# Expert index lists formed three experts ahead instead of two, and a plain row write for the first routed expert

### What does this kernel compute?

```python
def _L0_ffn_ref(x, Wr, W1, b1, W2, b2):
    ...
    scores = jax.nn.softmax(xt @ Wr, axis=-1)
    G, idx = jax.lax.top_k(scores.T, k)
    X_in = xt[idx]
    h = jax.nn.gelu(jnp.einsum('ekd,edh->ekh', X_in, W1) + b1[:, None, :], approximate=False)
    X_e = jnp.einsum('ekh,ehd->ekd', h, W2) + b2[:, None, :]
    contrib = (G[..., None] * X_e).reshape(E * k, D)
    out = jnp.zeros((N, D), dtype=x.dtype).at[idx.reshape(-1)].add(contrib)
    return out.reshape(B, S, D)
```

### What does the change do?

The index lists are formed three experts ahead of their use in place of two (`LISTS = 3`); the gathers keep their distance (`AHEAD = 2`). The one-hot matrix of the third routed expert (rx = 2) is built before the loop. Its list product now stands between the two halves (h = 0 and h = 1) of the first expert's `first`, and the list of rx = 3 stands after the second half, where that of rx = 2 stood. The scatters of the first routed expert write their rows without the add; `d_acc` holds zeros at that point.

```diff
@@ -1182,6 +1182,7 @@
     AHEAD = 2
+    LISTS = 3
...
@@ -1287,9 +1288,13 @@
             for k in range(NS):
                 if k % 4 == 0:
                     pool.wait_ge(y_rdy, 2 * rx + k // 4 + 1)
-                nc.gpsimd.indirect_dma_start(out=g.d_acc, out_offset=bass.IndirectOffsetOnAxis(ap=idx[:, rx + 1, k:k + 1], axis=0),
-                                             in_=Y[rx % 2][:, k, :], in_offset=None,
-                                             compute_op=ALU.add).then_inc(scat, 16)
+                place = bass.IndirectOffsetOnAxis(ap=idx[:, rx + 1, k:k + 1], axis=0)
+                if rx == 0:
+                    put = nc.gpsimd.indirect_dma_start(out=g.d_acc, out_offset=place, in_=Y[0][:, k, :], in_offset=None)
+                else:
+                    put = nc.gpsimd.indirect_dma_start(out=g.d_acc, out_offset=place, in_=Y[rx % 2][:, k, :], in_offset=None,
+                                                       compute_op=ALU.add)
+                put.then_inc(scat, 16)
...
@@ -1397,6 +1402,7 @@
         for rx in range(AHEAD):
             onehot(rx)
             index(rx)
+        onehot(AHEAD)
...
@@ -1416,9 +1422,11 @@
             if e:
-                if rx + AHEAD < NR:
-                    onehot(rx + AHEAD)
-                    index(rx + AHEAD)
+                if rx == 0:
+                    index(AHEAD)
+                if rx + LISTS < NR:
+                    onehot(rx + LISTS)
+                    index(rx + LISTS)
...
@@ -1455,8 +1463,8 @@
             if rx >= AHEAD:
                 pe.wait_ge(wT_cp, 1)
-            if rx > AHEAD:
-                pe.wait_ge(gg_cp, rx - AHEAD)
+            if rx > LISTS:
+                pe.wait_ge(gg_cp, rx - LISTS)
...
@@ -1524,7 +1532,7 @@
         def gates(b):
-            pe.wait_ge(l_free, min(b + AHEAD + 1, NR))
+            pe.wait_ge(l_free, min(b + LISTS + 1, NR))
...
@@ -1574,8 +1582,10 @@
                     first(it, h, c)
-            if e and e - 1 + AHEAD < NR:
-                lists(e - 1 + AHEAD)
+                if e == 1 and h == 0:
+                    lists(AHEAD)
+            if e and e - 1 + LISTS < NR:
+                lists(e - 1 + LISTS)
```

### What does the profiler show before the change?

The page is one execution under the profiler, slowest core; times in us unless marked ns, Lnnn a source line. Parts: engine busy times, 40 slices in busy tenths (PEclk is TensorE's granted clock), DMA queues, the critical chain, the costliest instruction groups (busy, mean ns, idle before and its releaser), DMA issues.

```text
span 956.4 us, 16301 instructions
## 1 busy us (share of the span) xinstructions
PE 798.6 (84%) x5862; PEld 386.6 (40%) x5862; DVE 585.4 (61%) x1505; ACT 448.5 (47%) x726; POOL 408.2 (43%) x533
## 2 busy tenths in 40 slices
PE   4587999889898989896688698889975778998887
PEld 3223333333333333233234344444433445666555
DVE  3676767667676676626576333330238758887885
ACT  1003555445455455572332333333334858887763
POOL 7211012323232322031002387888755569886423
PEclk9757999999999999997799797889995989999999
DMA  5211344144424142130300133333330011111111
GB/s 130 68 43 35 84 133 99 35 100 145 100 60 99 58 97 61 30 106 34 101 0 18 30 43 43 45 45 43 34 44 23 5 26 26 24 34 24 25 27 34
DMA packets 69111, 52.88 MB, mean 55 GB/s; under 512 B 20641, under 2 KB 62057, under 8 KB 68457
## 3 DMA queue, kind: packets, MB, share of 16 engines
q1 hardware_dynamic: 59176, 44.28, 17.9%
q0 software_dynamic: 9856, 7.58, 6.1%
HBM read 31.76 MB, written 18.23 MB: 52 GB/s over the span
## 4 chain that ended last, share of the span: by engine, by line
PE 50%; DVE 19%; POOL 10%; issue 8%; DMA 6%; ACT 3%; SPq 2%; POOLq 1%; another core or an unknown queue 0%; DVEq 0%; ACTq 0%
PE bank L387 7%; PE bank L404 7%; POOL d_acc L1290 6%; DVE MX L793 6%; PE ps_s L362 5%; PE ps_o L1494 3%; PE b1ps L1984 3%; PE b1ps L1995 3%; PE bank L407 2%; PE ps_s L371 2%; POOL XG L1280 2%; DVE R L1386 2%; PE b1ps L2008 2%; DMA Q<-d_q 2%; PE ps_h L1482 2%
## 5 line engine op out<-in xcount | busy, mean ns | idle before, releaser
L793 DVE TENSOR_REDUCE MX<-bank 128x1 f32<-128x512 f32 (+3 forms) x352 | 215.8, 639 | 84.1 <-PE bank L407 80.4
L578 ACT ACTIVATE PR<-ps_s 128x1024 f32<-128x1024 f32 x160 | 158.9, 1023 | 153.5 <-PE ps_s L371 88.6
L404 PE MATMUL bank<-K,Q 96*128 96x512 bf16 (+3 forms) x512 | 134.2, 322 | 32.6 <-DVE MX L793 18.1
L404 PEld LDWEIGHTS bank<-K,Q 96*128 96x128 bf16 x512 | 44.2, 101 | 152.1 <-DVE MX L793 115.0
L362 PE MATMUL ps_s<-Q,K 99*128 99x512 bf16 x320 | 96.6, 391 | 2.0 <-DMA Q<-d_m 2.0
L1290 POOL DMA_INDIRECT d_acc<-Y,idx x56 | 87.6, 1565 | 20.3 <-issue 16.5
L407 PE MATMUL bank<-maskT,identb 128*128 128x128 bf16 (+2 forms) x352 | 91.4, 260 | 0.0
L1280 POOL DMA_INDIRECT XG<-d_tab,idx x56 | 54.1, 966 | 87.1 <-DVE idx L1395 70.2
L387 PE MATMUL bank<-PR,VE 128*32 128x512 f32 x640 | 89.5, 633 | 0.0
L1494 PE MATMUL ps_o<-H,w 128*128 128x512 f32 x176 | 88.4, 652 | 0.0
L1614 ACT ACTIVATE H<-ps_h,b1T 128x512 f32<-128x512 f32 x88 | 60.3, 687 | 44.0 <-PE ps_h L1482 35.6
(11 more groups left out here) (346 smaller groups left out, 1395.8 us busy)
## 6 DMA issues: line engine op xcount, KB each, us to landing
Q<-d_q SPq DMA_DIRECT2D x24, 384.0 KB
d_q<-qs SPq DMA_DIRECT2D x24, 128.0 KB, 2.3
X<-L_attn_x SPq DMA_DIRECT2D x8, 256.0 KB, 4.6
w<-L_ffn_W SPq DMA_DIRECT2D x8, 256.0 KB, 3.7
d_acc<-zrow SPq DMA_DIRECT2D x1, 2048.0 KB, 9.5
w<-L_ffn_W SPq DMA_DIRECT2D x1, 2048.0 KB, 9.5
AC<-d_acc SPq DMA_DIRECT2D x8, 256.0 KB, 2.9
d_y<-ysb SPq DMA_DIRECT2D x112, 18.0 KB
```

Of the source, the lines that this page charges most:

```text
L404: nc.tensor.matmul(ps_mx[G % 2][:, x * w:(x + 1) * w], Q[b % QB][0:KR, h, P * g:P * g + P], K[b % QB][0:KR, 0:w], start=(x == 0), stop=Fal ...
L578: nc.scalar.activation(PR[t % 2][:, 2 * half:2 * half + 2, :], ps_s[half][:, :].rearrange("p (a f) -> p a f", a=2), ACT.Exp, scale=DH ** - ...
L793: nc.vector.tensor_reduce(MX[b % 2][:, c:c + len(hs)], ps_mx[G % 2][:, 0:len(hs) * w].rearrange("p (x w) -> p x w", w=w), AX_X, ALU.max).t ...
```

### How long did it take before?

| what | value |
|---|---|
| median of 3 runs | 956.1 us (953.84 to 958.4) |
| profiled execution, its own time | 958.1 us |
| its span, as the profile shows it | 956.4 us |
| mean granted clock of TensorE | 0.916 |
| busy in the span: PE, DVE, ACT, POOL | 84%, 61%, 47%, 43% |
| share of the chain that ended last: PE, DVE, POOL | 50%, 19%, 10% |
| POOL, scatters of line 1290, 56 of them | 87.6 us busy, 1565 ns each, 559.5 to 706.3 us |
| POOL, gathers of line 1280, 56 of them | 54.1 us busy, 966 ns each, 517.2 to 659.0 us |

### What was expected?

The prediction took POOL, issuing gathers and scatters, to bound the kernel from 549.5 us to the stage's end at 709.6 us. Later first scatters (+3.1 us) and the plain write (-4.9 us) summed to -1.8 us: 954.3 us, range 951.0 to 958.8.

### Faster or slower?

The kernel now needs 2.2% more time.

The changed kernel takes 979.97 us (median of 10 runs, 972.14 to 984.18) against 959.61 us for the kernel before (10 runs, 951.73 to 967.17): ratio 1.0224, 95% interval 1.0184 to 1.0264. It is slower by about 20 us. The profiled execution took 983.48 us, with a span of 981.7 us and a mean granted clock of 0.903.

The account below looks back on a forecast made before the run.

Parts of the forecast that it names:

- POOL bounds the stage, and its idle time before the third list would shrink by about 3.5 us without much use: POOL, idle 11.65 us before the third expert's gathers: these start about 3.5 us earlier, at most 0.9 us of it usable.
- A plain scatter costs POOL what a gather costs, so eight give back 4.9 us: First expert's scatters on POOL: eight plain ones at 0.95 + 0.30 us take 10.0 us where adding ones took 14.97.
- The first expert's second product starts 3.7 us later, since the fourth list and its one-hot matrix come first: On PE: one-hot matrix done at 551.3 us, then list, transposes and gate products; second product near 554.1 instead of 550.34.
- The scatters of the first expert begin 3.1 us late: On POOL: first expert's Y is done near 562.4 us, so its scatters begin near 562.6 instead of 559.51.
- The second expert's Y also comes 3.7 us late, before POOL asks for it: Second expert's Y, some 3.7 us later, arrives near 582.3 us, before POOL asks at 582.8, so it adds no wait.
- The sum: Later first scatters, +3.1 us, and the plain write, -4.9 us, give -1.8 us, shifting all later POOL work.
- The strongest way to the slower side: A plain scatter holds POOL 1.56 us like an adding one, leaving only the later Y: 959.2 us; slower by over 0.5%: 0.08.

### Why was the prediction wrong?

The main cause, first: the kernel became 20 us slower because the signals with which PE hands over two index lists, those of the fourth and fifth routed expert (rx = 3 and 4), arrive late while POOL waits for what hangs on them. In the kernel before they came 0.3 and 2.5 us after PE's list products, while POOL had scatters in hand; now they come 5.0 and 13.3 us after. When POOL issues plain indirect DMAs (gathers, or scatters without the add) every 1.25 us, PE's completion signals can reach the other engines that late. With the whole change and only those DMAs spaced to 1.92 us, the two lists came 0.6 and 0.8 us after their products, and the ratio to the kernel before fell from 1.0224 to 1.0122 although POOL had about 17 us more to do (the intervals, up to 1.0191 and from 1.0184, just touch).

They are not always late: in the kernel before, the second product of the first expert ended at 557.47 us, 8 us into such a series of gathers, and ACT took it at 557.51.

For each routed expert the work passes from PE's list product to DVE's copy of the list, then to PE's gate products and second product, to Y on DVE and to the scatters on POOL. The hold of a list is the time from the end of its product to DVE's copy. Point by point:

- *POOL bounds the stage, and its idle time before the third list would shrink by about 3.5 us without much use.* Right. The gathers came 3.60 us earlier, counted from the first gather, and POOL then waited 14.47 us for the first Y.
- *A plain scatter costs POOL what a gather costs, so eight give back 4.9 us.* Right in size: 10.22 us against 14.97, so 4.7 us. Not foreseen is what denser DMAs do to others. With the plain write alone the ratio was 1.0024 (0.9979 to 1.0069), and ACT's gelus of the second expert started 3.5 us apart.
- *The first expert's second product starts 3.7 us later, since the fourth list and its one-hot matrix come first.* This is the first failed step. It let the list product, the row transposes and the gate products follow each other at their own durations. The gate products also wait for DVE's copy of the list, and that came 5.0 us after the product. The second product started 8.8 us later (33.11 us to 41.95 us after the first gather): 3.8 us of order of work, as foreseen, and 5.0 us of hold. With the third expert's gathers held back until PE had delivered the list and the transposes, the hold was 0.03 us.
- *The scatters of the first expert begin 3.1 us late.* They began 10.56 us late. Besides the 5.0 us of hold, the path from the start of the second product to the end of Y took 10.6 us in place of 8.3: PE ran part of it at the lower clock. It had stood idle for 2.40 us up to 556.60 and then for 4.50 us up to 562.99, the second time for the held list. The granted clock was 1.00 of full speed (2.4 GHz) from 549 to 559 us, 0.50 (1.2 GHz) from 559 to 569, and 1.00 again from 571; in the kernel before it was 1.00 from 550 to 559 us, where its second product ran. The second product took 9.44 us where it had taken 7.13. 8.8 and 2.3 us, less 0.6 us of slack that stood between Y and the scatters before, are the 10.56.
- *The second expert's Y also comes 3.7 us late, before POOL asks for it.* This is the second failed step, and the dearer one. (The prediction puts this Y at 582.3 us; its own rows give 577.45 + 0.69 + 3.7 = 581.8, and nothing hangs on the difference.) Plain scatters and gathers now form one dense series of 20 us (575.45 to 595.40), and the next list product falls into it. Its signal came 13.3 us late, and POOL waited 15.37 us for the second Y. With the add put back in the first expert's scatters, that list product ended 9 us into adding scatters: its list came at once (0.04 us), and the second expert's scatters started 79.5 us after the first gather in place of 88.2. The kernel took 969.44 us.
- *The sum.* Forecast was +3.1 - 4.9 = -1.8 us. Measured is +10.6 at the first scatters, -4.7 for the plain write and +15.1 for POOL's new wait (15.37 less the usual 0.30), 21 us together, which is what the last scatter shows (20.78) and close to the difference of the medians (20.36).
- *The strongest way to the slower side* was named as a plain scatter that costs as much as an adding one. The slower side came by another way, one that the trace of before showed: there the list product that started at 521.88 us and took 0.96 us was copied by DVE only at 527.21 us, 4.4 us after its end, while POOL gathered, and no engine was named as its releaser ("remote"). The prediction did not ask what such a wait would cost once it moved onto the path.

How far a view of PE can be trusted here: the Trainium skill, "Perfetto Trace Analysis", section "Per-instruction lifecycle", says that TensorE's end in the profile is estimated and that its semaphore update goes out only after PSUM has acknowledged the writes. The trace agrees that the two can part: the list product ends at 584.71 us in the profile, and the semaphore moved at 598.02. The Trainium skill, "SBUF — State Buffer", section "Who interferes with whom", says that a DMA does not contend with a compute engine for its ports. PE's starts fit that: the row transposes start at 584.56 us, before the list product ends. The signals were late all the same, so the absence of a port conflict didn't mean that PE's results were available.

What is shown and what is not: that a dense series of plain indirect DMAs holds the signals of these two lists is shown by spacing them, by replacing eight of them with adding ones, and by moving sixteen of them. Why it spares some signals, such as that of the first expert's second product in the kernel before, and not others, is not shown. As the profile's end of a product is modelled, the traces also do not tell whether PE's results were ready on time and only their signals late, or the results themselves were late. Through which part of the chip the DMAs act is not shown either. The number of packets differs between the two kinds (below), and spacing changes how many are in flight, so both descriptor traffic and completion traffic remain possible. About half of the excess (ratio 1.0112) remains with the gathers held back; there the profile shows the second expert's scatters (rx = 1) starting 3.6 us later than before, and the rest of the difference was not traced.

### What carries over to other kernels?

Before work is moved, look in the old trace for waits that end long after the instruction they wait for has ended ("remote", or a releaser long done), and ask on which side of the bottleneck they will stand afterwards; here the delays of two lists, 0.3 and 2.5 us that cost nothing, became 5.0 and 13.3 us on the path. Cheaper DMA instructions are also denser ones: if other engines exchange signals at that time, count the gain only after a run. Where a handshake must be quick, keep a long unbroken series of gathers or plain scatters off it, or put other work between them.

### What did the runs show of the hardware that was not expected?

- PE's completion signals came up to 13.3 us after the modelled end of its instructions while POOL issued plain indirect DMAs every 1.25 us, and then three right behind each other, 0.06 us apart. Others came without delay under gathers that were as dense: a second product that ended at 557.47 us in the kernel before was taken at 557.51.
- At 1.92 us from one plain DMA to the next the delay of a list was 0.6 to 0.8 us. Under adding scatters, 1.86 us apart, it was 0.04 us for a product that ended 9 us into them, and 2.5 us for one that ended 3 us into them, behind gathers.
- An adding scatter of 128 rows occupied POOL for 1.55 us and a plain one for 0.97 us. The software queue's packets fell from 9856 to 8960 at equal bytes (7.58 MB), so a plain scatter has 896 / 8 = 112 packets fewer than an adding one. The software queue's rows of the pages before and after (packets, MB, share of 16 engines):

```profile
q0 software_dynamic: 9856, 7.58, 6.1%
...
q0 software_dynamic: 8960, 7.58, 5.4%
```
